# Key turns one step later, a second order of the narrow attention tiles, and output projections dealt six products to a wide step

## The chip, the cores and the metric

One Trainium2 chip, eight cores, each running the same program on its own part of the data. The metric is the device time in microseconds of the slowest core, a median over runs. The engines are PE (TensorE, matrix products), ACT (ScalarE), DVE (VectorE), POOL (GpSimd) and SP (SyncE, which here only issues transfers). Each works through its own list of instructions in the order in which it is written, and they wait for one another by counting semaphores. PSUM, into which PE writes, has eight banks of 128 x 512 f32.

## What is computed

```python
x = L0_attn_x                                              # (2, 4096, 2048) f32
x = x + attn(layernorm(x))                                 # 16 heads, 4 kv heads, d = 32 + 32, dv = 64
x = x + ffn(layernorm(x))

# attn: queries, keys (one half with rope), values; keys and values of the first 3072 tokens
# averaged in blocks of 64 (48 pooled keys), the last 1024 stay; causal mask; softmax; out @ Wo
# ffn:
routing_weights, _ = top_k(x @ gate_w, 2)                  # 8 experts
h = square(relu(x @ up_w)); shared = h @ down_w            # 2048 -> 8192 -> 2048
y = shared + (x @ expert_weight) * routing_weights.sum(-1, keepdims=True)
return layernorm(y) * ln_gamma + ln_beta
```

## The kernel before

Each core owns 1024 tokens, eight row tiles of 128 (tt = 0 to 7). Everything is written out by hand, engine by engine; the order of the work is the order of the code of `tensor_program`, `vector_program`, `scalar_program`, `gpsimd_program` and `sync_program`. There are five stages.

**Projection stage** (35 steps `s`, to some 196 us, then rotated pooled keys up to 209 us). In step s PE turns and pools the normalised tile s-2 and multiplies the tile that is due by `wq` or `wkv` (L632). A key tile that was projected in step `KVSTEP[t]` is copied by ACT (L1269), rotated by POOL (L442 to L447) and then turned by PE (`turn`, L656) and copied back by ACT (`turned`, L1209) in step `ktstep(t)`. Both stand first in their step: what PE and ACT have further in that step waits behind them.

**Narrow stage** (up to 258 us). Row tiles u = 0 to 5 see only 48 pooled keys. Per tile: `narrow_scores` (PE, L674), minimum, maximum, subtraction (DVE, L1044 to L1051), exponential (ACT, L1288), sum and division (DVE, L1063 to L1067), `narrow_transposes` (PE, L686), copy (ACT, L1302), `narrow_values` (PE, L703), copy into `OTv` (ACT, L1309). Between them PE projects the queries of the last two tiles (`late_queries`, L632, 16 products each), which DVE scales (`queries`, L980), and starts the first two wide score groups.

**Wide stage** (`for a in range(NWS)`, 35 steps, 258 to 391 us). Heads n = 0 to 31 of row tiles 6 and 7; n >= 16 have 1072 keys, the others 560. Step a holds `wide_scores(a)` (L716 to L719), DVE's minimum of them (L1077), ACT's exponential (L1224), and for n = a - 2 `probability_transposes` (L596, copied by ACT L1190), for n = a - 3 the values (L854). Beside these, one output projection (`output_projection(tt, seg, bank)`, eight products, L553) of a row tile tt < 7 stands in each of the steps 0 to 27, with DVE's `residual` (L943, L946) behind it. A finished row tile is normalised twice by DVE (`rounded` L958, `second_norm` L933) and goes through POOL (L502, L505) and two transposing transfers of SP; 11 steps after its first projection its `gate` (48 small products, L574 and L577) stands on PE. `side(a, lag)` says which row tile and segment is due. Steps 28 to 34 have no projection.

**Expert stage** (391 to 524 us). PE runs the gate of tile 6, the four projections of tile 7, and then four column groups c of eight products of 16 matrix products (`expert(c, tt)`, L607). Group c reads `web[c % 2]`. `web[1]` lies over the first part of the `wo` weights, so POOL issues the load for c = 1 (L499) only when all 32 output projections are done (`s_wo` at 32). Behind it POOL issues five `wu` blocks (L509), `web[0]` for c = 2 when c = 0 is done (L511), a `wd` block of twice the size (L515), and `web[1]` for c = 3 when c = 1 is done (L518). All of them go through one queue of POOL.

**Up and down projections and the last norm** follow (524 us to the end).

Of the kernel before, what the change touches and what calls it, by code (L numbers as in the profile page):

```python
# [19 lines left out]
NQT = 8  # L20
# [4 lines left out]
PKEY = 64  # L25
# [124 lines left out]
def build_program():  # L150
# [16 lines left out]
    with ExitStack() as stack:  # L167
# [149 lines left out]
        ktstep = lambda t: KVSTEP[t] + 2  # L317
# [42 lines left out]
        def side(a, lag):  # L360

            return ((a - lag) // 4, (a - lag) % 4) if lag <= a < lag + 4 * NSIDE else (None, None)
# [179 lines left out]
        def tensor_program(e):  # L542
# [7 lines left out]
            def output_projection(tt, seg, bank):  # L550

                for k in range(8):
                    op = e.matmul(pv(512 * bank, 512), OTv[:, k, 128 * tt:128 * (tt + 1)],  # L553
                                  wov[:, k, 512 * seg:512 * (seg + 1)], start=(k == 0), stop=(k == 7))
                op.then_inc(s_wo)
# [24 lines left out]
            def probability_transposes(n, g):  # L580

                kt0, cnt = wgroups(n)[g]
                if n >= NLATE and g == 2:
                    if n > NLATE:
                        wait_wide_group(e, n - 1, 2)
                    else:
                        e.wait_ge(s_x1, 4 * NSIDE - 1)
                elif n > NLATE:
                    wait_wide_group(e, n - 1, g)
                elif g >= 2:  # L590
# [188 lines left out]
            for a in range(6 + 3):  # L779
                if a < 6:  # L780
                    narrow_scores(a)
                if a == 0:
                    late_queries(6, 1)
                if a == 1:
                    e.wait_ge(s_v, LKEY)
                    e.wait_ge(d_em, 16)
                    for m in range(LKEY):
                        e.matmul(pv(3072, 256, 0, PKEY), ematb[:, 64:128], V2v[:, m, :], start=(m == 0), stop=False)
                    e.matmul(pv(3072, 256, 0, PKEY), ematb[0:NPOOL, 0:64], V2v[0:NPOOL, 8, :],
                             start=False, stop=True).then_inc(s_vm)  # L790
                if a == 5:
                    turn(NB7)
                if 0 <= a - 2 < 6:
                    if a == 2:
                        e.wait_ge(s_qf, 12)
                    narrow_transposes(a - 2)
                if a == 2:
                    late_queries(7, 0)
                if a == 7:
                    wide_scores(1)  # L800
                if 0 <= a - 3 < 6:
                    narrow_values(a - 3)
                if a == 4:
                    late_queries(7, 1)
                if a == 5:
                    turn(NB7 + 1)
                if a == 6:
                    e.wait_ge(s_na, 6)
                    e.wait_ge(s_b7e, NB7 + 2)
                    e.wait_ge(d_wm, 16)  # L810
                    wide_scores(0)

            e.wait_ge(s_nte, 12)
            e.wait_ge(s_no, 12)
            e.wait_ge(d_wo, 16)
            e.wait_ge(s_wgh, 1)
            e.wait_ge(s_wgl, 1)
            for a in range(NWS):
# [10 lines left out]
                gt, gs = side(a, 11)  # L829
                if gs == 0:  # L830
                    e.wait_ge(s_wov, (a - 3) // 2)
                    gate(gt)
                tt, seg = side(a, 0)
                if tt is not None:
                    if tt == 6 and seg == 0:
                        e.wait_ge(s_wov, 8)
                    if a >= 2:
                        e.wait_ge(s_x1, a - 1)
                    output_projection(tt, seg, 6 + seg % 2)
                if 0 <= a - 2 < NW and len(wgroups(a - 2)) == 3:  # L840
                    probability_transposes(a - 2, 2)
                if 0 <= a - 3 < NW and (a - 3) % 2 == 1:
# [5 lines left out]
                    if side(a, 11)[1] == 0 or side(a, 12)[1] == 0:  # L848
# [544 lines left out]
```

## Time and profile before

| | us |
|---|---|
| median of 3 runs (1418.58 to 1419.83) | 1419.16 |
| the profiled execution | 1427.91 |
| span of its slowest core (core 0), clock 0.976 | 1426.4 |
| spans of the eight cores | 1426.4, 1417.5, 1414.4, 1419.0, 1415.6, 1421.2, 1422.4, 1417.4 |
| PE busy on core 0 | 1295.9 (91%) |
| DVE, ACT, POOL busy | 499.1, 324.2, 234.7 |

All rows come from this one execution. It took 8.75 us longer than the median of the plain runs, and core 0 is 4.0 us longer than the next core, so a sum made on core 0 is set beside one made on other cores. The up and down projections, L894 and L914, hold two thirds of PE's time and are not touched; the change lies in the first 530 us.

### The profile page before, as it was taken

Reading aid. Unit: us, or ns where it says so; the run is one execution under the profiler, and the core shown is the slowest. Engines: PE = TensorE matmul, PEld = TensorE weight load, DVE = VectorE, ACT = ScalarE, POOL = GpSimd, SP = SyncE. Lnnn points to the kernel's source line nnn. Section 1 sums busy time; section 2 is a strip of 40 time slices with the busy share of each in tenths; the row PEclk is TensorE's granted clock in tenths of the full one; section 3 lists DMA queues with packets and bytes.
Section 4 is the critical chain, followed back from the end, with each engine's and each line's share of the span. In section 5 each row is a group of like instructions: output and inputs, shape, how many; then the busy total and the mean of one; then the engine's idle time right before and its main releaser. Section 6 shows DMA issues by size and latency. Waiting matters only on the chain.

```text
span 1426.4 us, 19469 instructions; the slowest of 8 cores (1414.4 to 1426.4 us)
## 1 busy us (share of the span) xinstructions
PE 1295.9 (91%) x7209; PEld 610.5 (43%) x7209; DVE 499.1 (35%) x861; ACT 324.2 (23%) x606; POOL 234.7 (16%) x193
## 2 busy tenths in 40 slices
PE   1259986999899899999999999999999999999997
PEld 1125543344544344444444444444444444444443
DVE  6549827688620000330240231131142142001445
ACT  4448843545621111001001001100100100111211
POOL 1014422154430000000000000000000000000563
PEclk9999998899799999999999999999999999999999
DMA  9999509678669829209309408506705804832234
GB/s 235 254 224 261 179 9 183 132 216 184 145 108 163 129 33 169 35 9 172 57 0 154 82 1 131 106 1 108 129 1 86 138 14 64 156 62 119 89 126 170
DMA packets 73771, 165.14 MB, mean 116 GB/s; under 512 B 34512, under 2 KB 45392, under 8 KB 65360
## 3 DMA queue, kind: packets, MB, share of 16 engines
q0 software_dynamic: 31696, 86.72, 38.0%
q1 hardware_dynamic: 41984, 77.18, 17.6%
q8 instruction: 60, 0.98, 0.3%
q14 instruction: 31, 0.25, 0.1%
HBM read 226.49 MB, written 16.78 MB: 171 GB/s over the span
## 4 chain that ended last, share of the span: by engine, by line
PE 78%; DMA 9%; DVE 5%; issue 4%; ACT 2%; POOL 1%; DVEq 0%; ACTq 0%; SPq 0%; POOLq 0%
PE PSA L914 30%; PE PSA L894 29%; PE PSA L607 6%; PE PSA L632 5%; DMA arena<-xb 3%; PE PSA L553 2%; DMA arena<-we 2%; DMA arena<-wu 2%; DMA arena<-wq 2%; PE PSA L770 1%; DVE arena L1077 1%; PE PSA L596 1%; DVE arena L943 1%; DVE arena L933 1%; DVE stat L927 1%
## 5 line engine op out<-in xcount | busy, mean ns | idle before, releaser
L894 PE MATMUL PSA<-arena 128*128 128x512 bf16 x2048 | 444.1, 379 | 2.3 <-ACT arena L1200 1.1
L914 PE MATMUL PSA<-arena 128*128 128x512 bf16 x1952 | 428.6, 379 | 3.6 <-DVE arena L1112 3.6
L894 PEld LDWEIGHTS PSA<-arena 128*128 128x128 bf16 x2048 | 199.8, 98 | 245.6 <-issue 5.5
L914 PEld LDWEIGHTS PSA<-arena 128*128 128x128 bf16 x1952 | 190.9, 98 | 235.0 <-issue 6.4
L1124 DVE TENSOR_TENSOR arena<-PSA,arena 128x512 f32<-128x512 f32 x224 | 155.0, 692 | 252.0 <-PE PSA L914 252.0
L1344 ACT ACTIVATE arena<-PSA 128x1024 bf16<-128x1024 f32 x61 | 62.4, 1023 | 698.7 <-PE PSA L894 698.7
L1112 DVE TENSOR_TENSOR arena<-arena 128x1024 bf16<-128x1024 bf16 x61 | 42.2, 692 | 486.7 <-ACT arena L1344 486.7
L632 PE MATMUL PSA<-arena 128*128 128x512 bf16 x384 | 104.1, 403 | 17.2 <-DMA arena<-wq 15.1
L607 PE MATMUL PSA<-arena 128*128 128x512 bf16 x512 | 113.9, 385 | 3.7 <-DMA arena<-we 3.7
L531 POOL DMA_DIRECT2D arena<-wu x59 | 31.3, 530 | 376.0 <-PE PSA L894 376.0
L927 DVE BATCH_NORM_STATS2 stat<-arena 128x6 f32<-128x512 f32 x128 | 78.9, 680 | 27.5 <-DMA arena<-xb 27.4
L607 PEld LDWEIGHTS PSA<-arena 128*128 128x128 bf16 x512 | 50.4, 99 | 65.7 <-issue 7.7
L525 POOL DMA_DIRECT2D arena<-wd x7 | 6.2, 890 | 394.5 <-PE PSA L914 333.6
L553 PE MATMUL PSA<-arena 128*128 128x512 bf16 x256 | 66.2, 408 | 1.6 <-ACT arena L1309 1.6
L632 PEld LDWEIGHTS PSA<-arena 128*128 128x128 bf16 x384 | 34.8, 103 | 48.8 <-issue 26.6
L619 PE MATMUL PSA<-misc,arena 128*128 128x66 bf16 x384 | 26.1, 213 | 29.1 <-DMA misc<-pool 18.5
L502 POOL TENSOR_TENSOR arena<-arena 128x2048 f32<-128x2048 f32 x8 | 36.2, 4526 | 82.4 <-DVE arena L933 82.4
L625 PE MATMUL PSA<-identb,arena 128*128 128x128 bf16 x224 | 23.1, 237 | 29.3 <-ACT arena L1256 29.2
L1172 ACT ACTIVATE stat<-stat 128x1 f32<-128x1 f32 x48 | 14.5, 302 | 135.4 <-DVE stat L1145 89.6
L536 POOL TENSOR_TENSOR arena<-arena 128x2048 f32<-128x2048 f32 x7 | 31.6, 4510 | 80.7 <-ACT arena L1355 80.7
L1200 ACT ACTIVATE arena<-PSA,stat 128x512 f32<-128x512 f32 x32 | 22.0, 687 | 94.7 <-PE PSA L607 94.7
L1256 ACT CAST arena<-PSA 128x330 bf16<-128x330 f32 (+1 forms) x72 | 37.0, 591 | 20.4 <-PE PSA L619 20.4
(130 smaller groups left out, 881.9 us busy)
## 6 DMA issues: line engine op xcount, KB each, us to landing
arena<-xb SPq DMA_DIRECT2D x40, 1024.0 KB, 9.9
arena<-wu POOLq DMA_DIRECT2D x64, 512.0 KB, 13.3
arena<-wd POOLq DMA_DIRECT2D x8, 4096.0 KB, 30.9
arena<-we POOLq DMA_DIRECT2D x4, 2048.0 KB, 27.0
x1sp<-arena SPq DMA_DIRECT2D x8, 1024.0 KB, 4.3
arena<-x1sp SPq DMA_DIRECT2D x8, 1024.0 KB, 6.9
out<-arena SPq DMA_DIRECT2D x7, 1024.0 KB, 4.8
arena<-wq POOLq DMA_DIRECT2D x8, 512.0 KB, 15.4
```

What stands on the lines that cost most here:

```text
L502: e.tensor_tensor(out=xqt[tt % 3], in0=xqt[tt % 3], in1=betv, op=ALU.add).then_inc(s_x1b)
L536: e.tensor_tensor(out=yv[:, tt, :], in0=yv[:, tt, :], in1=gamv, op=ALU.mult).then_inc(s_yg)
L553: op = e.matmul(pv(512 * bank, 512), OTv[:, k, 128 * tt:128 * (tt + 1)], wov[:, k, 512 * seg:512 * (seg + 1)], start=(k == 0), stop=(k == 7))
L607: op = e.matmul(pv(512 * (i % 4), 512), xn2Tv[:, k, 128 * tt:128 * (tt + 1)], web[c % 2][:, k, :], start=(k == 0), stop=(k == KD - 1))
L632: op = e.matmul(pv(512 * bank, 512), xnT[xslot(t)][:, k, :], w[:, k, cols], start=(k == 0), stop=(k == KD - 1))
L894: op = e.matmul(pv(512 * pb, 512), wub[m % NWU][:, k, :], xn2Tv[:, k, 512 * seg:512 * (seg + 1)], start=(k == 0), stop=(k == KD - 1))
L914: op = e.matmul(pv(512 * (4 + c), 512), hblk(8 * p + k)[:, 128 * tt:128 * (tt + 1)], wdb[p % 2][:, k, 512 * c:512 * (c + 1)], start=(p == ...
L927: e.bn_stats(col(bn + 6 * s, 6), part(s)).then_inc(s_bn)
L1112: e.tensor_tensor(out=hblk(m), in0=hblk(m), in1=hblk(m), op=ALU.mult).then_inc(s_hs)
L1124: e.tensor_tensor(out=yv[:, tt, cs], in0=pv(512 * (4 + c), 512), in1=yv[:, tt, cs], op=ALU.add).then_inc(s_y)
L1256: e.copy(out=XP[:, k0:k0 + n, :, 2 * ORDER[t]:2 * ORDER[t] + 2], in_=pv(512 * (G % 4), KINDS * n).rearrange("p (k n c) -> p k n c", k=n, c ...
L1344: e.activation(out=hblk(m), in_=pv(1024 * (m % 2), 1024), func=AF.Relu).then_inc(s_h)
```

## The change

Four edits, all of them in the order of work; no product is added or left out.

1. `ktstep`: the turns of the key tiles stand in step `KVSTEP + 3` (at most 34) and no longer `KVSTEP + 2`.
2. The narrow stage is written out in another order on PE and ACT, and DVE scales the late queries at the end of a step and not at its start. The first output projection (tile 0, segment 0) goes into bank 2, ahead of the last `narrow_values`.
3. The 12 output projections of row tiles 4 to 6 (96 products) are dealt out six products to a step, in steps 16 to 31 (before: eight products in steps 16 to 27). A group can so begin in one step and end in the next. Norms, gates and residuals follow the step in which a group ends; the gates of tiles 4 and 5 stand in steps 29 and 33 (before: 27 and 31).
4. `expert(0, 0)` and `expert(0, 1)` stand in steps 32 and 33, `expert(0, 2)` behind step 34, all three ahead of the projections of tile 7. The gate of tile 6 goes behind `expert(0, 3)`, that of tile 7 behind `expert(1, 0)`.

POOL's and SP's code is unchanged.

```diff
-        ktstep = lambda t: KVSTEP[t] + 2
+        ktstep = lambda t: min(KVSTEP[t] + 3, PPSTEP)
...
-        NLATE = 4 * NSIDE - 2
-        wbank = lambda n, g: (3, 4, 6)[g] if n >= NLATE else 3 + (wgb[n] + g) % 2
+        wbank = lambda n, g: 3 + (wgb[n] + g) % 2
+        NEVEN = 16
+        seg_parts = [[(i, 0, 8)] if i else [] for i in range(NEVEN)]
+        for a in range(NEVEN, NW):
+            u0, u1 = 6 * (a - NEVEN), 6 * (a - NEVEN) + 6
+            seg_parts.append([(NEVEN + i, max(u0 - 8 * i, 0), min(u1 - 8 * i, 8))
+                              for i in range(u0 // 8, (u1 + 7) // 8)])
+        seg_parts += [[] for _ in range(NWS - NW)]
+        seg_done = [[i for i, _, k1 in parts if k1 == 8] for parts in seg_parts]
+        last_seg = [max(a for a in range(NWS) if 4 * tt + 3 in seg_done[a]) for tt in range(NSIDE)]
+        norm_of = {last_seg[tt] + 1: tt for tt in range(NSIDE)}
+        rest_of = {last_seg[tt] + 2: tt for tt in range(NSIDE)}
+        gate_of = {min(last_seg[tt] + 8, 33): tt for tt in range(NSIDE - 1)}
...
-                tt, seg = side(a, 0)
-                if tt is not None:
-                    if tt == 6 and seg == 0:
+                for i, k0, k1 in seg_parts[a]:
+                    if i == 24 and k0 == 0:
                         e.wait_ge(s_wov, 8)
-                    if a >= 2:
-                        e.wait_ge(s_x1, a - 1)
-                    output_projection(tt, seg, 6 + seg % 2)
+                    if i >= 2 and k0 == 0:
+                        e.wait_ge(s_x1, i - 1)
+                    output_projection(i // 4, i % 4, 6 + i % 2, k0, k1)
+                if a == NW:
+                    e.wait_ge(s_wm, NW)
+                    e.wait_ge(d_we[0], 16)
+                if a in (NW, NW + 1):
+                    expert(0, a - NW)
...
+            expert(0, 2)
             e.wait_ge(s_x1, 28)
-            gate(NSIDE - 1)
-
-
             e.wait_ge(s_wov, NW // 2)
-            e.wait_ge(s_wm, NW)
             e.wait_ge(s_wta, wgb[NW])
             for seg in range(4):
                 output_projection(7, seg, (6, 3, 4, 5)[seg])
-            e.wait_ge(d_we[0], 16)
-            for tt in range(NQT):
+            for tt in range(3, NQT):
...
```

On PE, in the narrow stage, from the scores of tile 2 on (L674 scores, L686 transposes, L703 values, L632 late queries, L663 turns of queries). Before:

```order
L674 MATMUL PSA<-arena 128x24 x16
L686 MATMUL PSA<-identb,arena 128x128 x8
L632 MATMUL PSA<-arena 128x512 x16
L674 MATMUL PSA<-arena 128x32 x16
L686 MATMUL PSA<-identb,arena 128x128 x8
L703 MATMUL PSA<-arena 64x256 x8
L674 MATMUL PSA<-arena 128x40 x16
L686 MATMUL PSA<-identb,arena 128x128 x8
L703 MATMUL PSA<-arena 64x256 x8
L632 MATMUL PSA<-arena 128x512 x16
L674 MATMUL PSA<-arena 128x48 x16
```

And in the changed kernel, where the lines are one to eleven higher:

```order
L675 MATMUL PSA<-arena 128x24 x16
L687 MATMUL PSA<-identb,arena 128x128 x8
L675 MATMUL PSA<-arena 128x32 x16
L633 MATMUL PSA<-arena 128x512 x16
L687 MATMUL PSA<-identb,arena 128x128 x8
L704 MATMUL PSA<-arena 64x256 x8
L675 MATMUL PSA<-arena 128x40 x16
L687 MATMUL PSA<-identb,arena 128x128 x8
L704 MATMUL PSA<-arena 64x256 x8
L675 MATMUL PSA<-arena 128x48 x16
L664 MATMUL PSA<-identb,arena 128x128 x4
L633 MATMUL PSA<-arena 128x512 x16
```

The scores of tiles 3 (128x32) and 5 (128x48) now stand ahead of the late queries of 16 products beside them, where they stood behind.

On DVE, the same place (L1044 minimum of a tile's scores, L1067 its division, L980 scaling of late queries). Before:

```order
L1067 TENSOR_TENSOR arena<-arena,stat 128x16x16
L980 TENSOR_TENSOR arena<-PSA,sv 128x512
L1044 TENSOR_TENSOR arena<-PSA,nmk 128x512
L1049 TENSOR_REDUCE stat<-arena 128x16
L1051 TENSOR_TENSOR arena<-arena,stat 128x512
```

In the changed kernel (L1053, L1076, L989 are these three):

```order
L1076 TENSOR_TENSOR arena<-arena,stat 128x16x16
L1053 TENSOR_TENSOR arena<-PSA,nmk 128x512
L1058 TENSOR_REDUCE stat<-arena 128x16
L1060 TENSOR_TENSOR arena<-arena,stat 128x512
L1072 TENSOR_REDUCE stat<-arena 128x16
L1074 RECIPROCAL stat<-stat 128x16
L1076 TENSOR_TENSOR arena<-arena,stat 128x16x24
L989 TENSOR_TENSOR arena<-PSA,sv 128x512
```

The scaling of queries has gone behind the whole of tile 3's work.

On PE, from the last step with scores to the experts (L596 probability transposes, L854 values, L574 and L577 gate, L553 output projection, L607 expert); before, with nothing between the last transposes and values but the gates:

```order
L596 MATMUL PSA<-arena 48x128
L854 MATMUL PSA<-arena 64x128 x18
L596 MATMUL PSA<-arena 128x128 x8
L596 MATMUL PSA<-arena 48x128
L854 MATMUL PSA<-arena 64x128 x18
...
L577 MATMUL PSA<-wgh,misc 128x8 x16
L553 MATMUL PSA<-arena 128x512 x32
L607 MATMUL PSA<-arena 128x512 x32
```

In the changed kernel (L597, L863, L585, L560, L608 are these):

```order
L597 MATMUL PSA<-arena 128x128 x8
L560 MATMUL PSA<-arena 128x512 x6
L597 MATMUL PSA<-arena 48x128
L597 MATMUL PSA<-arena 128x128 x8
L608 MATMUL PSA<-arena 128x512 x16
...
L608 MATMUL PSA<-arena 128x512 x16
L597 MATMUL PSA<-arena 48x128
L863 MATMUL PSA<-arena 64x128 x18
L608 MATMUL PSA<-arena 128x512 x16
L560 MATMUL PSA<-arena 128x512 x32
L608 MATMUL PSA<-arena 128x512 x16
```

Three expert products stand ahead of the 32 products of tile 7's projection, which all used to come before the first.

## Rows read from the trace of the kernel before

**Rows 1.** Busy time by stretch, core 0: us, engines, PEclk, DMA share, GB/s

```profile
180.00:190.00 10.00, 7.46 (x62) 4.03 (x60) 2.55 (x7) 9.33 (x18) 1.42 (x4) 0.91 0.01 2
...
219.00:236.00 17.00, 9.32 (x87) 4.54 (x80) 11.19 (x20) 5.11 (x11) 4.21 (x5) 0.80 1.02 184
236.00:258.00 22.00, 13.70 (x110) 6.24 (x110) 12.79 (x22) 12.89 (x26) 4.14 (x4) 0.66 1.06 215
...
332.00:366.00 34.00, 33.05 (x288) 15.83 (x286) 28.43 (x62) 19.78 (x47) 14.93 (x5) 0.95 0.75 168
366.00:391.80 25.80, 21.27 (x296) 14.06 (x296) 13.44 (x37) 15.77 (x37) 12.45 (x3) 0.69 0.59 144
```

**Rows 2.** PE's waits, key turns: us in total, times, longest us

```profile
PE PSA L656 <- POOL arena L447: 6.1, 4, 2.4
```

**Rows 3.** DVE in order of time, a late query's scaling: start, us, [idle before <-releaser]

```profile
230.40 0.69 DVE L980 TENSOR_TENSOR arena<-PSA,sv 128x512 bf16<-128x512 f32 x1 [4.21 <-PE PSA L632]
```

**Rows 4.** PE in order of time, end of the narrow stage

```profile
247.99 0.58 PE L663 MATMUL PSA<-identb,arena 128*128 128x128 bf16 x4 [4.78 <-ACT arena L1213]
...
258.21 3.57 PE L553 MATMUL PSA<-arena 128*128 128x512 bf16 x8 [1.65 <-ACT arena L1309]
...
264.46 0.39 PE L716 MATMUL PSA<-arena 64*128 64x512 bf16 x1
```

**Rows 5.** PE in order of time: scores of head 16, then a later step

```profile
315.43 0.60 PE L716 MATMUL PSA<-arena 64*128 64x512 bf16 x2
...
336.53 0.81 PE L854 MATMUL PSA<-arena 128*64 128x128 bf16 x18
337.27 0.60 PE L716 MATMUL PSA<-arena 64*128 64x512 bf16 x2
...
338.25 0.62 PE L596 MATMUL PSA<-arena 128*128 128x128 bf16 x8
338.71 1.89 PE L553 MATMUL PSA<-arena 128*128 128x512 bf16 x8
```

**Rows 6.** DVE in order of time, three successive minima of wide scores

```profile
339.25 1.26 DVE L1077 TENSOR_SCALAR_CACHE_REDUCE arena<-PSA 128x1072 f32<-128x1072 f32 x1
...
343.71 1.26 DVE L1077 TENSOR_SCALAR_CACHE_REDUCE arena<-PSA 128x1072 f32<-128x1072 f32 x1
...
346.91 1.26 DVE L1077 TENSOR_SCALAR_CACHE_REDUCE arena<-PSA 128x1072 f32<-128x1072 f32 x1
```

**Rows 7.** Chain that ended last, core 0: start us, us, what

```profile
390.39 0.99 PE PSA L574 x32
...
391.81 9.24 PE PSA L553 x32
...
462.72 30.55 DMA arena<-we
...
493.51 30.39 PE PSA L607 x128
```

**Rows 8.** The same chain on core 6

```profile
462.14 29.24 DMA arena<-we
491.65 27.80 PE PSA L607 x128
```

**Rows 9.** What L607 waited for on core 6: us, times

```profile
DMA arena<-we: 2.4, 1
```

**Rows 10.** Issue of the load of L499 on core 6

```profile
L499 POOL DMA_DIRECT2D arena<-we x1: 1207/1207/1207, 401.0 to 401.0; - x1
```

**Rows 11.** The same load on core 0, from issue to landing

```profile
L499 POOL DMA_DIRECT2D arena<-we x1: 1204/1204/1204, 401.6 to 401.6; - x1
...
DMA to landing us min/median/max: 23.4/23.4/23.4
```

**Rows 12.** The wd block of L515 on core 0, from issue to landing

```profile
L515 POOL DMA_DIRECT2D arena<-wd x1: 901/901/901, 436.3 to 436.3; - x1
...
DMA to landing us min/median/max: 44.0/44.0/44.0
```

More of the change, by code:

```diff
@@ L582, in probability_transposes @@
                 kt0, cnt = wgroups(n)[g]
[L583 to L590, printed above, removed]
+                if g >= 2:
                     wait_wide_group(e, n, g - 2)
@@ new lines, in tensor_program @@
+            narrow_transposes(0)
+            narrow_scores(3)
+            late_queries(7, 0)
+            narrow_transposes(1)
+            narrow_values(0)
+            narrow_scores(4)
+            narrow_transposes(2)
+            narrow_values(1)
+            narrow_scores(5)
+            e.wait_ge(s_qf, 15)
+            turn(NB7)
+            late_queries(7, 1)
+            narrow_transposes(3)
+            narrow_values(2)
+            turn(NB7 + 1)
+            e.wait_ge(s_na, 6)
+            e.wait_ge(s_b7e, NB7 + 2)
@@ L884, in tensor_program @@
                     expert(c, tt)
+                    if c == 1 and tt == 0:
+                        gate(7)
             e.wait_ge(s_y0, 32)
@@ L1035, in vector_program @@
             for a in range(6 + 1):
[L1036 to L1037 removed]
+                if a == 1:
+                    queries(6, 1, 2)
                 if a < 6:
@@ L1068, in vector_program @@
                                     op=ALU.mult).then_inc(s_nn)
+                if a == 3:
+                    queries(7, 0, 3)
+                if a == 5:
+                    queries(7, 1, 2)
             for a in range(NWS):
@@ L1092, in vector_program @@
                                     op0=ALU.mult, op1=ALU.min, accum_out=col(2)).then_inc(s_wd)
-                tt, seg = side(a, 4)
-                if seg == 0:
-                    rounded(tt)
-                if seg == 1:
-                    second_norm(tt)
-                if a == 1:
-                    residual(0, 0, 6)
-                tt, seg = side(a, 0)
-                if tt is not None and a >= 1:
-                    residual(tt, seg, 6 + seg % 2)
-            top_two(6)
+                if a in norm_of:
+                    rounded(norm_of[a])
+                if a in rest_of:
+                    second_norm(rest_of[a])
+                if a == 1:
+                    residual(0, 0, 2)
+                for i in seg_done[a]:
+                    residual(i // 4, i % 4, 6 + i % 2)
             for seg in range(4):
@@ new lines, in narrow_exp, with narrow_turned @@
+            def narrow_exp(u):
+                e.wait_ge(s_nb, u + 1)
+                if u >= 3:
+                    e.wait_ge(s_nt, 2 * (u - 1))
+                e.activation(out=PN[u][:, :, 0:nk(u)], in_=sN[u], func=AF.Exp).then_inc(s_np)
+            def narrow_turned(u):
+                for g in range(2):
+                    e.wait_ge(s_nt, 2 * u + g + 1)
+                    if u >= 2 and g == 0:
+                        e.wait_ge(s_nv, u - 1)
+                    e.copy(out=PTN[u % 2][:, 4 * g:4 * g + 4, :], in_=pv(512 * (4 + g), 512)).then_inc(s_nte)
@@ new lines, in narrow_out @@
+            def narrow_out(u):
+                e.wait_ge(s_nv, u + 1)
+                for par in range(2):
+                    e.copy(out=OTv.rearrange("p (b a) c -> p a b c", a=2)[:, par, :, 128 * u:128 * u + 128],
+                           in_=pv(512 * (6 + par), 512).rearrange("p (b c) -> p b c", b=4)).then_inc(s_no)
+            narrow_exp(0)
+            narrow_exp(1)
+            e.wait_ge(s_vm, 1)
+            for p0 in (0, 64):
+                e.activation(out=V2v[p0:p0 + 64, 8, :], in_=pv(3072, 256, 0, 64), func=AF.Copy,
+                             scale=vsc[0:64, :]).then_inc(s_vme)
@@ new lines, in scalar_program @@
+            narrow_turned(0)
+            narrow_exp(2)
+            narrow_turned(1)
+            narrow_exp(3)
+            narrow_out(0)
+            narrow_turned(2)
+            narrow_exp(4)
+            narrow_out(1)
+            turned(NB7)
+            narrow_turned(3)
+            narrow_exp(5)
+            narrow_out(2)
+            turned(NB7 + 1)
+            narrow_turned(4)
+            narrow_out(3)
+            narrow_turned(5)
+            narrow_out(4)
+            wide_exp(0)
```

137 lines of the change are left out of this document (49 added, 88 removed).

## The prediction

> **What bounds the kernel now.** I read the spans and clocks of the cores first, then the chain that ended last, then PE's waits, busy time by stretch, and last PE, DVE and ACT in order of time from 196 to 530 us. Outside that stretch the order of work is the same. Three places in it leave PE idle or slow.
>
> The narrow stage, 219 to 258 us, is a chain that goes round PE, DVE and ACT. PE is busy for 9.32 of 17 us and 13.70 of 22 us, at a granted clock of 0.80 and 0.66, where 0.5 is the lower level of 1.2 GHz [rows 1]. The wide stage is full: 33.05 of 34 us at 0.95 [rows 1]. Its tail, from 366 us, has no projections left and is not: 21.27 of 25.8 us, at 0.69 [rows 1], and the low clock reaches into the projections of tile 7, 9.24 us for 32 products [rows 7] where eight take 1.89 us at full clock [rows 5].
>
> The experts hang on their weights. The load for c = 1 is issued on core 0 at 401.6 us, right behind the last projection, which ends at 391.81 + 9.24 = 401.05 [rows 7, 11]. The last load, for c = 3, is issued at 462.72 and takes 30.55, though the first one took 23.4 [rows 7, 11]. The reason is what lies ahead of it in POOL's queue: the wd block was issued at 436.3 and landed 44.0 later, at 480.3 [rows 12], and the last load landed 13 us behind it, at 493.27 [rows 7]. c = 3 starts at 493.51 [rows 7]. So on core 0 the queue works without a gap from the first of these loads to the last, 493.27 - 401.6 = 91.7 us. On core 6 it is 462.14 + 29.24 - 401.0 = 90.4 us [rows 8, 10]. PE needs nearly as long: core 6 waits only 2.4 us for it [rows 9].
>
> **Part 1, key turns one step later.** PE waited 6.1 us in four turns for POOL's rotation, 2.4 at most [rows 2]. The turn of the last key tile stays in step 34, and its wait with it; the other three lose theirs. Up to 4 us could come of it. But ACT is next: it is busy for 9.33 of 10 us in 180 to 190 [rows 1], and PE's groups wait for its copies. ACT's own gain is the time in which it stood behind a turn. Walking the last four steps I get 1.3 us. The ends are 0 and 4.
>
> **Part 2, the narrow order.** Before, the scores of tile 3 stood behind 16 products of late queries and DVE's minimum behind their scaling, for which DVE idled 4.21 us until 230.40 [rows 3]; tile 5 met the same once more. Now both tiles' scores come ahead, and DVE does them at once. What is late next is ACT: its copies of tile 1's transposes stand ahead of the exponential of tile 3, and these transposes are still behind the late queries. So the first of the two waits gains DVE 5 us but the chain only 1 to 2. The second gains more: the minimum of tile 5 comes some 5 us sooner, and PE's idle time of 4.78 us ahead of the last turn of queries [rows 4] falls to about 3, since it then hangs on ACT's list alone. Last, the first output projection (3.57 us at the low clock, after 1.65 us of idle time [rows 4]) moves into the time in which PE waited for ACT's copies of tiles 4 and 5. My walk, with the durations of the trace, brings PE to the second output projection 5.7 us sooner. PE then comes out of a pause again and repeats some low-clock work that lay before 264.46 [rows 4] in the old order, about 1.4 us. I take 4.3. The wo weights are no new wait by that walk (they would be, were the gain over 8 us). The ends: 1, if ACT's order binds twice, and 6, if the clock doesn't fall.
>
> **Part 3, six products a step, and three experts in the tail.** From the scores of head 16, at 315.43 [rows 5], to the end of tile 7's projections, at 401.05, are 85.6 us. I rebuild this stretch from PE's work at full clock. A step is 0.98 for the scores (337.27 to 338.25), 0.46 and about 0.2 for nine transposes, and 0.74 for values (336.53 to 337.27) every second step [rows 5]: 2.0 us. Six of eight products in 1.83 net (1.89 less the overlap [rows 5]) are 1.37. 16 steps of 3.4 make 54; three gates of 1.4 each (390.39 to 391.81 [rows 7]) make 4.2. Steps 32 to 34 have two sets of transposes (1.3), two of values (1.5), a gate (1.4) and three expert products of 27.80/8 = 3.475 each [rows 8], 10.4: in all 14.6. Tile 7 at full clock is 4 x 1.83 = 7.3. The sum is 80.1.
>
> Can DVE keep up? A step with a residual takes it 346.91 - 343.71 = 3.20 us, one with a norm as well 343.71 - 339.25 = 4.46 [rows 6]. With 12 residuals and 6 norms in 16 steps that is at most 16 x 3.2 + 6 x 1.26 = 58.8 us, against PE's 58.2. Nearly level, so there will be some waiting: I put 3% on it, the idle share of 332 to 366 us [rows 1], 2.4 us, and get 82.5, or 3.1 us less than 85.6 although 10.4 us of expert work came in and one gate (1.4) went out. I take 3.0. The ends: 5.5, without any waiting, and 0, with 6% and a spell of low clock.
>
> So the last projection, and with it the first of the expert loads, comes 1.3 + 4.3 + 3.0 = 8.6 us sooner.
>
> **Part 4, the loads.** Behind the last projection PE has three expert products less (10.4) and a gate more (1.4). On core 6 its work from there to c = 3 was 491.65 - 400.45 - 2.4 = 88.8 us [rows 8, 9] (400.45 being the issue of 401.0 [rows 10] less the 0.55 of core 0); now it is 80, with about a microsecond for the last residual. The queue still needs 90.4 to 91.7, as POOL's list is unchanged, and it never runs empty: the c = 2 load is issued some 9 us sooner but behind the same blocks. So the 9 us by which PE is now earlier are idle time ahead of c = 3, 10 to 12 us of it, and nothing of the three moved products is a gain past that point. c = 3 moves by the same 8.6 us as the first load.
>
> **The clock behind that wait.** Core 0, whose wait was the longer one, took 30.39 us for c = 3; core 6, which waited 2.4 us, took 27.80 [rows 7 to 9]. The difference, 2.6 us, is now paid on all cores. In the profiled execution core 0 paid it already, and would go from 1426.4 to 1417.8. The plain runs are 8.75 us shorter than that execution, so I take their slowest core to be like core 6: -8.6 + 2.6 = -6.0, and 1419.16 - 6.0 = 1413.2.
>
> **A rule of the skill that speaks against part 4.** The landings of the trace are in the order of issue: the wd block at 480.3, the last load at 493.27 [rows 7, 12]. The Trainium skill, page DMA: Bandwidth & Descriptors, section Queues, rings and completion order, says that completion is not first in, first out for an issuing engine. By that rule the last load could land ahead of the wd block; by the rows it doesn't.
>
> **Rivals.**
> A. The queue lets the last load pass, or is quicker when it is not hurried. It would have to be 12 us sooner relative to the first load; then PE is never idle there, the 2.6 us aren't paid either, and the time is 1413.2 - 10.7 - 2.6 = 1399.9. Against it: two cores with nearly the same 90 us. 4%.
> B. The narrow order is worth about 1 us and not 4.3, because ACT's list (copies ahead of exponentials) holds the chain. For it: ACT is busy 12.89 of 22 us in 236 to 258 [rows 1], as much as DVE. 1413.2 + 3.3 = 1416.5; with a smaller part 1 as well 1417.5. 16%.
> C. Slower. Dealt out over 16 steps, the projections keep each step as long as it was, because DVE's list, not PE's products, sets it: 4.46 us [rows 6]. Then steps 16 to 31 take 71.4 and not 60.6 us (58.2 and the waiting); the first load is issued 10.8 us later, and since the loads bind, all of it is paid: 1413.2 + 10.8 = 1424. It decides from a step of 60.6/16 + 6.0/16 = 4.16 us upward. For it: DVE's sum is as large as PE's. Against it: only 6 of the 16 steps have a norm. 12%.
> D. My forecast, parts 1 to 4 as they stand, 1408 to 1416.3: 68%.
>
> **How the numbers follow.** The likeliest is D: 1413.2. The upper ends of the three parts (4 + 6 + 5.5, with 2.6 paid back) would give 1406.3, the lower ends (0 + 1 + 0) 1420.8; they don't all fall together, so I take 1407.5 to 1419.5, which leaves out A, the worse half of C and the rims of D. A measurement of this kernel tells 0.2%, 2.8 us, from no change. Faster by more than that (under 1416.3) are D and A, with little of D lost: 0.72. Within it: B, 0.16. Slower (over 1422.0): C, 0.12.
>
> **What would show it.** The first expert load (L499) issued some 8 to 9 us sooner in core 0's time, 88 to 92 us from there to the landing of the last one, and PE waiting 10 to 12 us for it on every core, with c = 3 at 30 us or more. Steps 16 to 31 at 3.6 to 3.9 us each on DVE's minima, a granted clock near 1.00 from 316 us to the end of tile 7's projections, which take 7.3 us. The second output projection begins 5 to 7 us sooner; the idle time ahead of the last turn of queries is about 3 us. I am wrong if the first load is not sooner, or if the wait ahead of c = 3 stays under 5 us.

## The result, and the profile after

Before: 1419.16 us. After: **1414.19 us**, medians of 13 runs each. The ratio is 0.9967 with a 95% interval of 0.9958 to 0.9975: faster by 0.33%, some 5 us. The forecast was 6.0 us less. One of the 13 runs after took 1617.5 us, at a lower granted clock on four cores; runs of that kind are left out of the ranges and ratios here and below. The profiled execution of the new kernel took 1412.49 us, with a span of 1411.0 us on core 5; its eight cores lie between 1403.9 and 1411.0 us. That execution is shorter than most of the plain runs (1412.1 to 1419.06 us), and the one of before (1427.91 us) was longer than all of its own (1418.04 to 1420.62 us). So the two must not be subtracted; the stages tell where the time went. From the profile of each core, as medians of the eight cores, in us:

| stage | before | after | after, a second execution |
|---|---|---|---|
| start to pooled keys done (holds the key turns) | 207.4 | 203.5 | 207.2 |
| pooled keys done to the scores of head 16 (holds the narrow stage) | 106.2 | 98.1 | 99.6 |
| scores of head 16 to the issue of the first expert load | 85.2 | 88.8 | 88.9 |
| first expert load issued to the start of the up projection | 118.4 | 117.6 | 119.7 |
| first expert load issued to the landing of the last | 89.3 | 86.1 | 88.5 |
| up projection to the end | 900.4 | 899.6 | 900.0 |

The narrow stage gave 6.6 to 8.1 us. The stretch that ends at the first expert load, which the dealing was to shorten, became 3.6 us **longer**. The first row differs by 3.7 us between two executions of the changed kernel, so it cannot show the key turns' 1.3 us. The queue, from the first load to the landing of the last, took 3.2 us less in one execution and 0.8 in the other. The rest hardly moved.

The narrow stage, PE in order of time on core 5 (start us, us, idle before and its releaser), answers to [rows 4]:

```profile
223.02 4.51 PE L633 MATMUL PSA<-arena 128*128 128x512 bf16 x16
...
231.47 3.62 PE L633 MATMUL PSA<-arena 128*128 128x512 bf16 x16
...
235.82 0.40 PE L664 MATMUL PSA<-identb,arena 128*128 128x128 bf16 x4
238.98 0.58 PE L717 MATMUL PSA<-arena 64*128 64x512 bf16 x1 [2.76 <-ACT arena L1223]
...
248.09 3.57 PE L560 MATMUL PSA<-arena 128*128 128x512 bf16 x8 [3.52 <-DMA arena<-wo]
...
254.22 1.89 PE L560 MATMUL PSA<-arena 128*128 128x512 bf16 x8
```

Three things stand there. The last turn of queries, at 235.82, has no idle time ahead of it any more (before, on this core, 4.77 us); the pause is now 2.76 us and stands behind it, ahead of the first wide scores, which wait for ACT's copy of that turn (L1223). The late queries take 4.51 and 3.62 us; on the same core before they took 5.84 and 6.34:

```profile
221.92 5.84 PE L632 MATMUL PSA<-arena 128*128 128x512 bf16 x16
234.54 6.34 PE L632 MATMUL PSA<-arena 128*128 128x512 bf16 x16
```

And the first output projection waits 3.52 us for the `wo` weights, a wait that the old kernel did not have. The load's own rows (issue, then landing) on core 5: it is issued at 210.4 and is there 37.4 us later, at 247.8.

```profile
L496 POOL DMA_DIRECT2D arena<-wo x1: 884/884/884, 210.4 to 210.4; - x1
...
DMA to landing us min/median/max: 37.4/37.4/37.4
```

Four of the eight cores wait for `wo`, for 1.5 to 4.8 us. Two things meet in it: counted from the pooled keys, PE gets to this projection some 12 us sooner than before, and on these four cores the load took 35.5 to 38.6 us, where before it took 31.7 to 34.9 on all eight. Why it took longer is open. The stretches that answer to [rows 1], on core 5 (busy us of PE, PEld, DVE, ACT, POOL; then PEclk, DMA share, GB/s):

```profile
219.00:236.00 17.00, 13.04 (x144) 7.24 (x144) 15.34 (x25) 8.77 (x18) 2.77 (x3) 0.90 1.02 195
236.00:254.00 18.00, 9.96 (x58) 3.81 (x56) 8.05 (x17) 9.22 (x20) 4.13 (x4) 0.62 1.06 228
...
320.00:330.00 10.00, 8.91 (x91) 4.23 (x87) 7.43 (x19) 5.27 (x11) 7.08 (x2) 0.83 0.49 152
...
350.00:360.00 10.00, 9.93 (x90) 4.81 (x89) 9.09 (x19) 7.21 (x18) 2.45 (x1) 1.00 0.92 239
...
370.00:380.00 10.00, 8.98 (x116) 5.41 (x116) 5.04 (x12) 5.61 (x13) 1.09 (x1) 1.00 0.59 121
```

The same core before, in the first of these stretches:

```profile
219.00:236.00 17.00, 11.03 (x92) 5.29 (x93) 11.69 (x21) 5.33 (x11) 2.28 (x2) 0.72 1.02 190
```

In these 17 us PE is now busy for 13.04, where it was 11.03, and the granted clock is 0.90 and not 0.72 (on core 0 before it was 9.32 us at 0.80 [rows 1]). The tail, from 370 us, runs at 1.00, where it was 0.69 on core 0 [rows 1]. But from 320 to 330 us there is a spell of low clock, inside the dealt steps. On core 0 it is deeper:

```profile
310.00:320.00 10.00, 9.49 (x82) 4.66 (x83) 6.51 (x16) 5.62 (x12) 5.49 (x2) 0.56 0.95 195
320.00:330.00 10.00, 9.65 (x80) 4.50 (x79) 6.21 (x15) 6.37 (x17) 0.00 (x0) 0.92 0.23 93
```

Five cores (0 to 3 and 7) have 10 us with a granted clock of 0.50, which begin 11 us behind DVE's first minimum of step 16, and just these need 88.8 to 88.9 us from the scores of head 16 to the first load. On the three others 10 us have 0.83 at the lowest, and they need 86.1. So the deeper spell goes with 2.7 us.

DVE's minima of steps 16 to 31 (first and last start), on core 5 and then on core 0, are (370.3 - 312.1)/15 = 3.88 and (361.4 - 300.5)/15 = 4.06 us apart:

```profile
L1090 DVE TENSOR_SCALAR_CACHE_REDUCE arena<-PSA x16: 1256/1270/1275, 312.1 to 370.3; 128x1072 f32<-128x1072 f32 x16
```

```profile
L1090 DVE TENSOR_SCALAR_CACHE_REDUCE arena<-PSA x16: 1256/1273/1275, 300.5 to 361.4; 128x1072 f32<-128x1072 f32 x16
```

It is 3.88 on the three cores without the deeper spell and 4.06 on the five with it; before, the eight cores had 4.17 to 4.24. So the 15 steps became some 2 us shorter by the medians, and 4 to 5 without the spell. From the last minimum to the first expert load it is 26.0 us now on every core (core 5: 396.3 - 370.3), where it was 19.6 to 21.2. The three expert products and the missing gate add 9.0 us of work there, and by the medians some 5.6 us of that lengthen the stretch.

The chain that ended last, core 5, answers to [rows 7] (start us, us, what):

```profile
373.72 3.50 PE PSA L608 x16
...
380.07 3.47 PE PSA L608 x16
...
385.28 3.56 PE PSA L608 x16
388.84 6.92 PE PSA L560 x32
...
424.28 24.21 PE PSA L608 x112
448.53 0.49 issue
449.02 31.99 DMA arena<-we
481.01 0.25 issue
481.25 29.27 PE PSA L608 x128
```

The first three rows of 16 products are the early experts, then come the projections of tile 7 at full clock (6.92 us, before 9.24). The last load again has a `wd` block ahead of it, issued at 424.9 and landed 45.8 us later, at 470.7; it lands itself at 481.01. PE's wait for it, on this core:

```profile
L608 PE MATMUL PSA<-arena x512: 376/379/631, 373.6 to 510.1; 128*128 128x512 bf16 x171
its engine sat idle before it (us, times) until:
  DMA arena<-we: 5.2, 1
```

It is 5.2 to 8.7 us on the eight cores, where it was 0 to 3.7.

### The profile page after: what moved, and what is told of

It is laid out like the page before. It is cut to its first block, busy times and chain, and to the rows that moved or that the text cites. A ratio compares the mean times of both kernels' runs of the same rounds, so it can differ in the third digit from the quotient of the medians.

```text
span 1411.0 us, 19473 instructions; the slowest of 8 cores (1403.9 to 1411.0 us)
## 1 busy us (share of the span) xinstructions
PE 1289.6 (91%) x7209; PEld 607.3 (43%) x7209; DVE 498.7 (35%) x861; ACT 324.1 (23%) x606; POOL 233.8 (17%) x193
## 4 chain that ended last, share of the span: by engine, by line
PE 79%; DMA 10%; issue 4%; DVE 4%; ACT 2%; POOL 1%; DVEq 0%; ACTq 0%; SPq 0%; POOLq 0%
PE PSA L903 31%; PE PSA L923 31%; PE PSA L608 6%; PE PSA L633 5%; DMA arena<-xb 3%; DMA arena<-wo 3%; DMA arena<-we 2%; PE PSA L560 2%; DMA arena<-wq 2%; DVE arena L1090 1%; PE PSA L771 1%; DVE arena L952 1%; PE PSA L626 1%; DVE arena L942 0%; PE PSA L582 0%
## 5 line engine op out<-in xcount | busy, mean ns | idle before, releaser
L608 PE MATMUL PSA<-arena 128*128 128x512 bf16 x512 | 113.4, 382 | 6.1 <-DMA arena<-we 5.2
L608 PEld LDWEIGHTS PSA<-arena 128*128 128x128 bf16 x512 | 49.8, 98 | 66.6 <-issue 9.0
L560 PE MATMUL PSA<-arena 128*128 128x512 bf16 x256 | 67.0, 408 | 3.5 <-DMA arena<-wo 3.5
```

What stands on the lines that cost most here:

```text
L608: op = e.matmul(pv(512 * (i % 4), 512), xn2Tv[:, k, 128 * tt:128 * (tt + 1)], web[c % 2][:, k, :], start=(k == 0), stop=(k == KD - 1))
```

## Experiments

Each kernel was timed beside the kernel before on the same chip, one of three, where the kernel before took 1425.5 to 1426.4 us. So ratios to before are compared, with 95% intervals. 0.1% is 1.4 us.

**The change once more, and its three parts.** First, the changed kernel without an edit.

> The changed kernel as it is, so that it stands on the same chip as the next three. All theories: 0.995 to 0.998 of the kernel before.

Measured: 0.9967 (0.9954 to 0.9981). PE waits 6.3 to 10.6 us ahead of c = 3 and, on all eight cores, 1.1 to 5.6 us for `wo`. The result holds on another chip, and both new waits are there.

Part 1 alone:

```diff
-        ktstep = lambda t: KVSTEP[t] + 2
+        ktstep = lambda t: min(KVSTEP[t] + 3, PPSTEP)
```

> The kernel before with the key turns one step later, alone. My step: the pooled keys are ready 1.3 us sooner (0 to 4), and since the loads and PE are level behind it, the time falls by 0.5 to 1.5 us. Rival (ACT is next and takes all of it back): within 0.3 us.

Measured: 0.9995 (0.9985 to 1.0005), which can't be told from nothing. PE's waits at the turns, core 0, answer to [rows 2], and then ACT beside them in the stretch of [rows 1]:

```profile
PE PSA L656 <- POOL arena L447: 1.7, 1, 1.7
...
PE PSA L656 <- ACT arena L1213: 1.4, 2, 0.7
```

```profile
180.00:190.00 10.00, 6.72 (x60) 3.63 (x59) 2.04 (x6) 9.55 (x17) 1.42 (x4) 1.00 0.00 0
```

Three of the four waits for POOL are gone, and ACT is busy for 9.55 of 10 us. Of 4.4 us of waiting for POOL removed there, at most about 2 reach the end; the 1.4 us of waiting for ACT are new. Whether ACT takes back all or only a part, the interval cannot tell.

Part 2 alone, the narrow lists of PE, DVE and ACT as in the change:

```diff
-            for a in range(6 + 3):
-                if a < 6:
-                    narrow_scores(a)
-                if a == 0:
-                    late_queries(6, 1)
...
+            narrow_scores(0)
+            late_queries(6, 1)
+            narrow_scores(1)
...
+            output_projection(0, 0, 2)
+            narrow_values(5)
```

> The kernel before with the narrow order alone (the first output projection in bank 2 included). Theory: the stretch from the pooled keys to the scores of head 16 falls from 106 us to 96 to 102, as in the changed kernel, with a wait of 0 to 5 us for the wo weights; the first expert load comes 5 to 9 us sooner, nothing takes it back behind it, and the time falls by 5 to 8 us, as much as the whole change or more. Rival (the narrow order only gains together with the later key turns or the new dealing): under 3 us.

Measured: 0.9958 (0.9944 to 0.9972), 6.0 us less. Up to the scores of head 16 it takes 100.2 us (before 106.2), from there to the first load 85.9 (before 85.2). Five cores wait 2.6 to 5.5 us for `wo`. So this part alone gives as much as the whole change (0.9967; the intervals overlap), and nothing is left for parts 1 and 3 together that could be told from zero.

**Part 3, taken apart.** The early experts taken out, the dealing kept:

```diff
-                if a == NW:
-                    e.wait_ge(s_wm, NW)
-                    e.wait_ge(d_we[0], 16)
-                if a in (NW, NW + 1):
-                    expert(0, a - NW)
...
-            expert(0, 2)
+            e.wait_ge(s_wm, NW)
+            e.wait_ge(d_we[0], 16)
...
-            for tt in range(3, NQT):
+            for tt in range(NQT):
```

> The changed kernel with expert(0, 0) to expert(0, 2) back behind the projections of tile 7; the dealing stays. Theory (the loads bind, so what stands ahead of the last projection delays all of it): the first load is issued 6 to 9 us sooner, PE's wait ahead of c = 3 falls to 0 to 3 us, and the time is 3 to 6 us under the changed kernel. Rival (the experts fill idle time of the tail and are a gain): 3 to 4 us over the changed kernel, by the idle time and low clock that come back.

Measured: 0.9915 (0.9901 to 0.9928), 7 us faster than the change itself, more than the theory had. The first load is issued 81.1 us behind the scores of head 16, where the change needs 88.8, and PE has no wait at all ahead of c = 3.

Not all of these 7.7 us are the experts'. Steps 16 to 31 are the same in both kernels, but only two of the eight cores had the deeper spell of low clock here, and five there. Compared like with like it is 81.0 for 86.1 us without the spell and 83.7 for 88.8 with it. On core 0, which had none here, DVE's minima are

```profile
L1086 DVE TENSOR_SCALAR_CACHE_REDUCE arena<-PSA x16: 1256/1272/1276, 302.0 to 360.1; 128x1072 f32<-128x1072 f32 x16
```

and the first load is issued at 380.9: 20.8 us behind the last minimum, where the change needs 26.0. So the three experts, 10.4 us of work, lengthen the stretch by 5.1 us and fill idle time for the rest. The chain of core 3 goes through four groups of products without a break:

```profile
385.17 8.53 PE PSA L560 x32
393.69 13.81 PE PSA L608 x64
...
431.48 79.46 PE PSA L608 x368
```

The dealing undone as well, eight products a step again, and no early experts:

```diff
-        NEVEN = 16
-        seg_parts = [[(i, 0, 8)] if i else [] for i in range(NEVEN)]
-        for a in range(NEVEN, NW):
-            u0, u1 = 6 * (a - NEVEN), 6 * (a - NEVEN) + 6
-            seg_parts.append([(NEVEN + i, max(u0 - 8 * i, 0), min(u1 - 8 * i, 8))
-                              for i in range(u0 // 8, (u1 + 7) // 8)])
-        seg_parts += [[] for _ in range(NWS - NW)]
+        seg_parts = [[(i, 0, 8)] if i else [] for i in range(28)] + [[] for _ in range(NWS - 28)]
```

> The changed kernel with eight products a step (steps 16 to 27) and all experts behind tile 7's projections: parts 1 and 2 of the change alone in its own frame. Theory: like the narrow order alone, 0.995 to 0.997 of the kernel before; against the same with six a step (0.9915) it shows what the dealing itself is worth, 4 to 7 us. Rival (the dealing is worth nothing without the early experts): the two are within 1 us, 0.991 to 0.992.

Measured: 0.9957 (0.9944 to 0.9971), and 85.9 us up to the first load. That is the narrow order's 0.9958 and 85.9 over again, so the key turns, and what else the change moves (tile 7's norm transposes stand three experts later, too), show nothing on top. Against it the dealing, without the experts, is worth 85.9 - 81.1 = 4.8 us of the stretch (3.8 between the quickest cores of the two, 84.8 and 81.0) and 0.42%, 6.0 us, of the time.

The same edit with the early experts kept:

> The changed kernel with the projections of tiles 4 to 6 in eight products a step again, steps 16 to 27, everything else kept (experts in steps 32 to 34). Theory: steps 16 to 27 go back to 4.4 us and steps 28 to 31, without projections, to 3.1 at a lower clock; the first expert load is issued 3 to 4 us later and the time is 3 to 4 us above the changed kernel. Rival (the experts in the tail alone made part 3): within 1 us.

Measured: 1.0013 (1.0003 to 1.0023), slower than before, and 6.6 us above the change, twice what the theory had. Up to the first load it takes 96.2 us, 10.3 more than without the experts. But the steps ahead of the experts, the same in both kernels, took 4.42 to 4.44 us on five cores here and on two cores there, so part of it is again not theirs. On core 5 of either kernel a step took 4.43 us; the minima with the experts, and then without:

```profile
L1084 DVE TENSOR_SCALAR_CACHE_REDUCE arena<-PSA x16: 1256/1258/1275, 304.1 to 370.6; 128x1072 f32<-128x1072 f32 x16
```

```profile
L1080 DVE TENSOR_SCALAR_CACHE_REDUCE arena<-PSA x16: 1256/1257/1275, 308.8 to 375.2; 128x1072 f32<-128x1072 f32 x16
```

Their first loads are issued at 398.5 and 396.6, that is 27.9 and 21.4 us behind the last minimum. So the early experts cost 6.5 us of the stretch here and fill 3.9 of their 10.4, less than the 5.3 in the dealt order.

One of the three experts moved behind tile 7's projections:

```diff
-            expert(0, 2)
...
-            for tt in range(3, NQT):
+            for tt in range(2, NQT):
```

> The changed kernel with expert(0, 2) behind the projections of tile 7 and not ahead of them. PE's work is the same. Theory: the first expert load is issued 3 to 3.5 us sooner and the last lands that much sooner, the time falls by 2.5 to 3.5 us, PE's wait ahead of c = 3 shrinks by as much. Rival (the order there is indifferent): within 1 us. A pause ahead of tile 7's projections (they wait for the last values' copy) could cost up to 1 us of it.

Measured: 0.9954 (0.9939 to 0.9970). The first load comes 83.3 us behind the scores of head 16, 5.5 sooner than in the change. Half of this is the spell of low clock, which one core had here: without it, it is 83.3 for 86.1, 2.8 us sooner, a little under the theory's 3 to 3.5. The time is 1.8 us less by the ratios, and the intervals overlap, so neither the theory's 2.5 us nor the rival's 1 us is excluded. PE's wait is 4.4 to 8.6 us.

**Part 4, the order of the loads.** In the changed kernel the load for c = 3 goes ahead of the `wd` block:

```diff
+            e.wait_ge(s_we, 16)
+            e.dma_start(out=web[1], in_=IN['we'][:, :, 1536:2048].rearrange("k p c -> p k c")
+                        ).then_inc(d_we[1], 16)
             e.wait_ge(s_gl, NQT)
             e.wait_ge(s_lo, NQT)
             e.dma_start(out=wdb[0], in_=IN['wd'][0:8].rearrange("k p c -> p k c"),
                         max_dma_last_dim=8192).then_inc(d_wd[0], 16)
-            e.wait_ge(s_we, 16)
-            e.dma_start(out=web[1], in_=IN['we'][:, :, 1536:2048].rearrange("k p c -> p k c")
-                        ).then_inc(d_we[1], 16)
```

> The changed kernel with one edit on POOL: the wd block of the down projection is issued behind the expert load of c = 3 and not ahead of it. Theory (the loads bind the experts): PE's wait ahead of c = 3, 5.2 to 8.7 us in the changed kernel, goes to 0, c = 3 takes 27.8 us again on every core, the time is 7 to 10 us under the changed kernel's 1414.2. Rival (the wait stands for PE's own lateness, or the loads are slowed by the chip's memory and not by what is queued ahead of them): under 2 us of change.

Measured: 0.9892 (0.9879 to 0.9906), 10.7 us faster than the change, a little more than the theory had. PE has no wait ahead of c = 3 on any core. The load of c = 3, and the `wd` block behind it, on core 1:

```profile
L521 POOL DMA_DIRECT2D arena<-we x1: 1147/1147/1147, 452.5 to 452.5; - x1
...
DMA to landing us min/median/max: 17.8/17.8/17.8
```

```profile
L525 POOL DMA_DIRECT2D arena<-wd x1: 881/881/881, 453.7 to 453.7; - x1
...
DMA to landing us min/median/max: 38.3/38.3/38.3
```

It lands at 470.3 us, well ahead of c = 3, and the chain of that core has no transfer left in it:

```profile
392.26 6.92 PE PSA L560 x32
...
427.79 79.46 PE PSA L608 x368
```

From the first load to the up projection it takes 108.5 us (117.6 in the change), 9.1 us less; the stretch ahead of the first load is shorter in the medians as well, 86.2 for 88.8, as three cores had the deeper spell and not five. That the loads bound the change is shown.

The same edit in the kernel before:

> The kernel before with the same edit on POOL. Theory: there the load came hardly later than PE (waits of 0.6 to 3.7 us on six cores, none on two), so the gain is 0.5 to 3 us, far less than in the changed kernel. Rival (wd behind costs or gives the same in both): a change as large as in the changed kernel.

Measured: 0.9974 (0.9961 to 0.9987), 3.7 us less, somewhat over the theory. From the first load to the up projection it takes 116.9 us (118.4 before), which is 1.5 us of it; the rest is not traced to a stage. There PE was nearly level with the loads, and only their edge was cut off. The edit is worth about three times as much in the changed kernel as in the kernel before.

Last, `wo` loaded in two pieces in that faster kernel, so that the first output projection waits for a quarter of it:

```diff
-            e.dma_start(out=wov, in_=IN['wo'].rearrange("k p c -> p k c")).then_inc(d_wo, 16)
+            for cs, done in ((slice(0, 512), d_wo), (slice(512, 2048), d_wor)):
+                e.dma_start(out=wov[:, :, cs], in_=IN['wo'][:, :, cs].rearrange("k p c -> p k c")).then_inc(done, 16)
...
             e.wait_ge(s_no, 12)
+            e.wait_ge(d_wor, 16)
```

> The changed kernel with the wd block behind the last expert load, and the wo load in two, columns 0 to 511 first, so that the first output projection waits for a quarter of it. Theory: no wait for wo ahead of the first output projection on any core (0 to 4.8 us before), cores closer together, and a time 1 to 4 us under that of the wd edit alone (0.9892 of the kernel before), so 0.986 to 0.989. Rival (the second part is awaited just as long two microseconds later): 0.989 as with the wd edit alone.

Measured: 0.9875 (0.9861 to 0.9888), the fastest of all: 1407.47 us where before took 1425.48. The first projection no longer waits; two cores still wait at the next step, 4.3 us on core 0 and 2.0 on core 7. Against the kernel without the split it is 0.17%, and the intervals overlap, so the split's own worth isn't settled.

And that kernel without the early experts:

> The version with the wd block behind and wo in two loads, with the three experts behind tile 7's projections. Without the late load nothing ties the early experts down, so here they should be a gain again: they fill the tail's idle time and keep the clock up. Theory: 2 to 4 us above the version with early experts (0.9875), so 0.989 to 0.991. Rival (early experts are no gain in any case): 0.987 to 0.988.

Measured: 0.9901 (0.9886 to 0.9916). Now taking the early experts out costs 0.26%, 3.7 us, where it had gained 7. The two intervals just touch (0.9886 and 0.9888), but the stages say the same: from the scores of head 16 to the up projection it is 81.0 + 117.8 = 198.8 us, with them 86.2 + 108.6 = 194.8, and no core of either kernel had the deeper spell. The experts lengthen the stretch ahead of the first load by 5.2 us here as well, but now what they leave out behind it, 9.2 us, counts in full. They do fill gaps and keep the clock up (1.00 behind the last minimum, 0.76 without them); it was the queue behind `s_wo` that turned this into a loss.

## Why the prediction was right, and where it was not

**The time** was right, 5.0 us less for a forecast 6.0, inside the range and on the right side. But steps missed in opposite directions, and the sum hides it. I had the first expert load 8.6 us sooner. From the pooled keys to that load it came 8.1 - 3.6 = 4.5 us sooner in the medians of the cores, 2.9 in the second execution, and part 1 adds 0.7 with a wide interval. In the profiled execution a queue 3.2 us shorter than before made up for most of what was missing. That the time came out so near is in part luck.

**Part 1, key turns.** Forecast 1.3 us, measured 0.7 with an interval of -0.7 to 2.1. Three of four waits for POOL went, as written, and waits for ACT came in their place. The size can't be told apart from 1.3 or from none.

**Part 2, the narrow order: the mechanism was right, the term mis-sized.** I took 4.3 us with 6 as an upper end; it measured 6.0 alone (0.9958), and 6.6 to 8.1 in the stages of the change. The idle time ahead of the last turn of queries was to fall to about 3 us; it is gone, and 2.76 us of waiting for ACT stand right behind that turn. What I had wrong is the walk with the durations of the old trace. It brought PE to the second output projection 5.7 us sooner; measured from the pooled keys it came 52.7 - 44.6 = 8.1 us sooner in the medians, with the wait for `wo` in it (6.6 with the narrow order alone). The clock was higher than in the old trace: the two late queries alone became 12.18 - 8.13 = 4.05 us shorter on core 5, and 2.4 to 2.8 on cores 1, 3 and 7. The 1.4 us of low-clock work that PE was to repeat behind it did come with the narrow order alone, where that rest up to the scores of head 16 is 1.8 us longer than before; in the change it is longer on two cores only, 0.5 us on core 6 and 1.5 on core 5. My sentence that `wo` would be no new wait failed: it is one of 1.5 to 4.8 us on four cores, and with the narrow order alone, at a gain of 6 us and not 8, of 2.6 to 5.5 on five, where the load also took longer than before.

**Part 3, six products a step and three experts in the tail: this step failed.** I had the stretch at 82.5 us, 3.0 less than on core 0 before. It is 86.1 at best and 88.8 on most cores. The projections of tile 7 are as forecast, and so are the steps on three cores, 3.88 us for 3.6 to 3.9; on the five others they take 4.06. Two terms were short. Waiting: in 85.76 us from the scores of head 16 PE was busy for 80.98 on core 5, so the work sum of 80.1 was right, but it waited 4.8 us, twice the 2.4 I allowed:

```profile
310.10:395.86 85.76, 80.98 (x751) 40.07 (x750) 60.80 (x136) 45.27 (x102) 34.70 (x9) 0.98 0.59 143
```

And the spell of low clock, 2.7 us, for which I had left room only in the lower end of this part, came on five of eight cores. The deeper fault is one of accounts. I wrote that the three moved products are no gain past the wait, but not the other half: what they add to the stretch ahead of `s_wo` is paid at the end when the loads bind. The sum that I called a gain of 3.0 was, in this stretch, a gain of 3.8 to 4.8 us by the dealing and a loss of 5.1 by the experts. In time it was a gain of 6.0 by the dealing, measured without early experts, and a loss of some 7 by the experts; what these times hold beyond the stretch is within the width of the intervals and was not traced.

**Part 4, the loads.** Right, and shown by taking the bound away (0.9967 to 0.9892). The wait was to be 10 to 12 us on every core and is 5.2 to 8.7. PE's own time in between was the 80 us forecast (86.1 less a wait of 6.6, in medians); what I had too long is the queue, 84.7 to 88.4 us in this execution (85.9 to 92.2 in the second) for 88 to 92. I had taken it from cores 0 and 6, the two longest before; the median of the eight was 89.3. Why it became shorter still, with POOL's list unchanged, is open. The c = 3 load took 32 to 35.5 us behind a `wd` block and 13.9 to 18.2 ahead of it, so it is the order of issue that mattered. And c = 3 did not come sooner by the 8.6 us of my sum, but by the 4.5 of the first load and the 3.2 of the shorter queue (2.9 and 0.8 in the second execution).

**The clock behind the wait.** I added 2.6 us. From the landing of the last load to the up projection it is 117.6 - 86.1 = 31.5 us after, 118.4 - 89.3 = 29.1 before: 2.4. Core 5's c = 3 took 29.27 us, that of five others 29.9 to 30.3.

**The rivals.** A (1399.9) is refuted: the loads landed in the order of issue here too, the `wd` block at 470.7 and the last load at 481.01. Of the other half of A, a quicker queue, 3.2 us came in one execution and 0.8 in the other, for the 12 it asked. The Trainium skill, page DMA: Bandwidth & Descriptors, section Queues, rings and completion order, says in its paragraph on the transfers that SP and ACT issue that completion is not first in, first out for an issuing engine. POOL's queue, in all 13 executions traced, shows no load that lands ahead of one issued before it, on any core. So here a load that is to land earlier has to be issued earlier. B, the narrow order worth 1 us, is refuted by 6.0 us alone. C, slower through steps as long as before, is refuted by 3.88 to 4.06 us a step, under its point of 4.16. But a slower kernel of that size does exist, the one with eight products a step and the experts early (1.0013), by a mechanism I had not listed: experts ahead of the last projection that fill 3.9 us of idle time and cost 6.5 ahead of loads that bind.

## What to carry to other kernels

Before work is moved ahead of an instruction, look who else counts on that instruction: if a queue of loads starts there and those loads bind, each microsecond by which filler delays it is paid in full, and the microseconds that it fills are no gain. Take such a bound away first, here by issuing the load that is needed next ahead of a larger one that is needed later; the same filler then changed from a loss of 7 us to a gain of about 4. And compare a stage between cores that had the same granted clock in it: here steps that are the same in two kernels took 2.7 us longer on some cores, and a median over cores can put that down to the edit. And cost a part by the kernel in which only that part is made, since two parts of opposite sign can give a sum that looks like a forecast come true.

## What the runs showed of the hardware

**The clock rose in the narrow stage.** On core 5, with PE busy for 13.04 instead of 11.03 of 17 us, and a wait of 4.2 us still in it, the granted clock was 0.90 and not 0.72, and 16 products took 4.51 and 3.62 us. I had priced this stretch with the durations of the old clock. Busy time alone does not order these stretches: core 0 before had 9.32 us at 0.80.

**It also fell where PE was hardly idle.** In the dealt steps it went down to 0.56 on core 0 in a stretch (310 to 320 us) ahead of which PE had been busy for 8.78 of 10 us at 1.00. In 350 to 360 us on core 5 PE is busy for 9.93 of 10 at 1.00, and in 370 to 380 for 8.98 at 1.00 as well. These busy times don't tell the stretches apart, and no run here settled what brings the fall on.

**The same code takes different times, and the clock goes with them.** Steps 16 to 31, dealt six products to a step, are the same in seven of the executions traced here, 56 cores in all. On 16 of them a stretch of 10 us has 0.50, and a step takes 4.05 to 4.07 us; on 38 the lowest is 0.83, with 3.87 to 3.89; on two it stays at 1.00, with 3.79. In the change it was five cores of eight in one execution and five, not the same ones, in the other.

**The changed kernel's runs spread more.** The plain runs of after lie between 1412.1 and 1419.06 us, those of before between 1418.04 and 1420.62. PE's wait for the last load differs by 3.5 us between cores of one execution, and that for `wo` by 4.8. A transfer's landing is then part of the path, with its own scatter, and the spell of low clock adds 2.7 us on some cores; which of the two makes the range wider was not tried.
